# Attention: scores of a unit issued ahead of both pieces of the maxima beside it

### What is the reference?

```python
# x: (8, 1024, 256), 16 heads of 16; then a feed-forward with fp4 rounding, 256 -> 704 -> 256
xn = (x - mu) / jnp.sqrt(var + 1e-06) * ln_g + ln_b
q, k, v = split(xn @ w_qkv.T + b_qkv)                   # 16 heads
scores = jnp.einsum('bhqd,bhkd->bhqk', q, k) * scale
scores = jnp.where(causal[None, None], scores, -jnp.inf)
probs = jax.nn.softmax(scores / 0.1, axis=-1)
probs = probs * gate
out = jnp.einsum('bhqk,bhkd->bhqd', probs, v)
x = _layernorm(x + (out @ w_out.T + b_out) * 0.1)
...
x = _layernorm(x + _L0_ffn_ref(x, L0_ffn_w_gate, L0_ffn_w_up, L0_ffn_w_down))
```

### Which lines change?

In the loop of TensorE over the units, both pieces beside a unit are now issued behind its scores. Before, the first was issued ahead of them and the second behind. VectorE's and ScalarE's programs are the same; the pieces keep their order among themselves.

```diff
                 for G in range(NGROUP):
                     for u, (s, _) in enumerate(UNITS):
                         to, es = beside(G, u)
-                        for e in es[:1]:
-                            piece(to, e)
                         scores(G, u)
-                        for e in es[1:]:
+                        for e in es:
                             piece(to, e)
                         if G + 2 == NGROUP and u == NUNIT - EARLY + TURN_SLOT:
                             pe.wait_ge(piece_max, NGROUP * NOPS)
```

### What does the profiler show before the change?

One profiled execution on the slowest core, in us unless ns is written; L12 is line 12 of the kernel. 1 busy time (PEld: TensorE's weight loads), 2 busy tenths in 40 slices (PEclk: granted clock), 3 DMA queues, 4 the chain that ended last, 5 costly groups with the idle time before them and its releaser, 6 DMA issues. The chain is left out here.

```text
span 1742.6 us, 31255 instructions
## 1 busy us (share of the span) xinstructions
PE 1678.5 (96%) x10436; PEld 953.5 (55%) x10436; DVE 1506.2 (86%) x4770; ACT 981.2 (56%) x1317; POOL 579.9 (33%) x673
## 2 busy tenths in 40 slices
PE   7999999999999999999999999979999999999996
PEld 3555544444444444444444444447777777777775
DVE  7788679889899898898988988559999999999986
ACT  3544457666666667676667667633444444444433
POOL 6766621011011020010201100346455554555542
PEclk9999999999999999999999999989999999999998
DMA  6987656365646455463646452010001000010001
GB/s 194 269 234 212 188 103 98 55 104 80 93 81 94 80 97 85 80 104 62 115 63 110 83 83 69 23 55 13 25 25 48 24 24 24 24 48 24 12 13 36
DMA packets 141807, 141.82 MB, mean 81 GB/s; under 512 B 52710, under 2 KB 106086, under 8 KB 141670
## 3 DMA queue, kind: packets, MB, share of 16 engines
q1 hardware_dynamic: 141676, 140.17, 38.8%
HBM read 87.89 MB, written 42.99 MB: 75 GB/s over the span
## 5 line engine op out<-in xcount | busy, mean ns | idle before, releaser
L385 DVE CUSTOM_DVE_ANT_0 masked<-mx,future 128x512 bf16<-128x512 f32 (+3 forms) x1468 | 735.1, 552 | 90.2 <-PE mx L350 81.4
L1154 ACT ACTIVATE pt<-st 128x1024 f32<-128x1024 f32 (+2 forms) x640 | 578.0, 937 | 255.9 <-PE st L1064 151.5
L1518 PE MATMUL psum<-hold,xqT 128*128 128x352 f32 x1024 | 316.9, 462 | 5.0 <-ACT sg L1591 3.0
L1080 PE MATMUL oo<-pt,vg 128*32 128x512 f32 (+3 forms) x3072 | 300.7, 494 | 0.2 <-ACT pt L1154 0.2
L350 PE MATMUL mx<-hold 96*128 96x512 bf16 (+3 forms) x1084 | 285.1, 329 | 13.7 <-DVE mneg L385 9.5
L1061 PE MATMUL st<-hold 99*128 99x512 bf16 (+3 forms) x1152 | 296.8, 327 | 0.1
L1518 PEld LDWEIGHTS psum<-hold,xqT 128*128 128x128 f32 x1024 | 190.6, 191 | 103.9 <-ACT sg L1591 4.7
L350 PEld LDWEIGHTS mx<-hold 96*128 96x128 bf16 x1084 | 93.7, 97 | 206.7 <-DVE mneg L385 148.5
L1064 PE MATMUL st<-identb,future 128*128 128x128 bf16 x1024 | 195.7, 220 | 0.0
L406 POOL CAST mparts<-mneg 128x32 bf16<-128x32 f32 x32 | 6.8, 212 | 539.3 <-DVE mneg L394 527.6
L1536 PE MATMUL psum<-hold,hT 128*128 128x256 f32 x768 | 177.0, 381 | 0.0
(11 more groups left out here) (133 smaller groups left out, 2123.8 us busy)
## 6 DMA issues: line engine op xcount, KB each, us to landing
hold<-qk_parts SPq DMA_DIRECT2D x288, 128.0 KB, 6.3
qk_parts<-parts SPq DMA_DIRECT2D x128, 192.0 KB, 3.1
attn<-in_x SPq DMA_DIRECT2D x16, 512.0 KB, 5.5
v_gated<-vp SPq DMA_DIRECT2D x16, 512.0 KB, 4.4
vraw<-v_gated SPq DMA_DIRECT2D x32, 256.0 KB, 4.6
attn<-oT SPq DMA_DIRECT2D x256, 32.0 KB
rs<-inverse_sums SPq DMA_DIRECT2D x32, 256.0 KB
hold<-in_x SPq DMA_DIRECT2D x16, 512.0 KB, 4.3
```

The source lines that it names most:

```text
L385: dve.tensor_tensor_reduce(out=env["masked"][:, bank_of(G, e), at:at + w], in0=bank[:, at:at + w], in1=mask, scale=-1.0, scalar=-MASKED, o ...
L1080: mm = pe.matmul(OO[32 * j:32 * j + 32, at:at + w], vg[:, G % VRING, kt, 32 * j:32 * j + 32], pt[:, s % RING, j, 0:w], start=(kt == 0), st ...
L1154: act.activation(pt[:, s % RING, heads[0]:heads[-1] + 1, 0:w], unit(u), ACT.Exp, scale=EXP_SCALE).then_inc(exp_done, 1)
L1518: mm = pe.matmul(psum[:, bank + part, 0:HALF], xqT[:, k, t * P:(t + 1) * P], w[:, k, part * HALF:(part + 1) * HALF], start=(k == 0), stop= ...
```

### How fast was the old version?

| what | value |
|---|---|
| median of 3 runs | 1745.72 us (1744.15 to 1752.5) |
| the profiled execution's own time | 1744.41 us |
| its span in the profile | 1742.6 us |
| TensorE busy | 1678.5 us (96%) |
| VectorE busy | 1506.2 us (86%) |
| ScalarE busy | 981.2 us (56%) |
| GpSimd busy | 579.9 us (33%) |
| mean granted TensorE clock | 0.990 |
| L385 reductions on VectorE, x1468 | 735.1 us busy, 552 ns mean, 90.2 us idle before |
| L350 pieces on TensorE (from `hold`, x1084) | 285.1 us busy, 13.7 us idle before |

### Faster or slower?

Change in run time: +1.4%.

The kernel with the change takes 1769.23 us (median of 4 runs, 1768.35 to 1770.44) against 1747.18 us for the kernel before (4 runs): 22 us more, ratio 1.0135, 95% interval 1.0115 to 1.0155. It is slower.

What follows compares the result with a forecast made beforehand. TensorE was taken to set the pace in attention, with VectorE close behind. Eight steps in each of 32 groups, at 0.04 to 0.1 us, were taken as 14 us slower: 1760 us, from 1734 to 1785.

Steps and rivals of the forecast that it cites:

- That only gaps change: Whole kernel: the change removes no instruction and swaps one piece of maxima with the scores of its unit.
- The gap around the sums: TensorE in attention: from the last piece ahead of the sums to the first behind, 1.22 us grows to 1.66.
- the step priced at 2.76 us: TensorE in attention, two units before the change: four 512-wide pieces, two scores and the sums take 2.76 us.
- The price of a late bank: Attention: fourth piece comes 1.10 us after the first, bank free after 1.14 us; step takes 2.80 instead of 2.76 us.
- The same cost was put on eight steps: In each of 32 attention groups, eight steps lose 0.04 to 0.1 us each: 10 to 26 us, taken as 14.
- The strongest way to the other side: Scores first behind sums cover piece waits, ScalarE starts earlier: 13 us, about 1733 us; chances 0.2 faster, 0.26 same.

### Why the prediction held, and which of its terms were off

The forecast was slower, 1760 us with 1734 to 1785 us as the range; measured were 1769.23 us, against 1747.18 us before. The direction and the cause held; the size was forecast at 14 us and was 22, and two of the terms behind it were wrong.

**The main cause.** The change lengthens the time around each of the sums in which TensorE hands VectorE no piece, by the scores of one unit, one call of `scores` (0.44 us at two heads of 512 columns), and sends two pieces together behind it. TensorE writes pieces (the scores for the row maxima) into three PSUM banks, and VectorE reduces a 512-wide one every 0.61 us. After the longer gap VectorE is behind, and TensorE, which issues in order, stops ahead of the second piece of a pair until a bank is free. Waits for these banks rose from 0.83 to 1.68 us in a group of attention (one batch and four heads, one of 32), and the group from 28.24 to 29.09 us: 0.85 us both times, some 27 us in 32 groups. From the first sums to the last the profiles have 25.9 us more. The Trainium skill, page "PSUM — Partial Sum Buffer", section "Engine vs sequencer instructions", says that matmuls start and complete in program order; the trace agrees, as the sums (the product of the exponentials and the values) behind the waiting piece start only at 942.37 us, 0.74 us after its pair began.

**That only gaps change** held: 31255 instructions in both, a reduction at 551 against 552 ns, the full clock from 300 to 1100 us in both, and VectorE busy 684.43 instead of 709.00 us there.

**The gap around the sums** was forecast to grow from 1.22 to 1.66 us. The growth is in the trace: from the start of the sums to the first reduction it was 1.53 us before and 1.97 us after. The gap itself is wider than forecast, 1.31 and 1.76 us between the starts of the pieces around the sums at 921.22 us before and 942.37 us after, because 0.31 us and not 0.22 us pass from the last piece to the sums (920.91 to 921.22). So the step priced at 2.76 us took 2.83 us already before. Two of the eight sums of a group have three steps and take 1.44 us instead of 1.00 us, which the forecast left out. Four runs tell this gap from its neighbours. With a piece put back ahead of the scores only in the 8 units of a group that follow sums, the loss was gone (ratio 0.9989 to the kernel before, 0.9979 to 0.9999), though ten other units kept their pairs; pairs that don't follow sums cost nothing on balance. With only those 8 units changed from the kernel before, the loss was 35 us (1.0201, 1.0184 to 1.0219). With both pieces ahead of the scores everywhere, so that a piece does follow the sums but scores come ahead of them, the loss was that of the change (1.0147, 1.0122 to 1.0172): the gap is as long, whichever side the scores are on. With reductions that read half of their columns, and so leave out half of the keys, the order cost 3.5 us instead of 22 (1721.78 against 1718.26 us): without a busy VectorE a gap costs little.

**The price of a late bank was mis-sized.** The sum put the fourth piece 1.10 us after the first and the bank free at 0.53 + 0.61 = 1.14 us, a wait of 0.04 us. In the stretch of the timeline that was read after the change, the first piece went out at 940.76 and the fourth's weights were loaded at 942.04, 1.28 us later: the reduction holds the bank for its 0.69 us, not for the 0.61 us from one to the next, and some 0.06 us pass until the load. The fourth piece was 0.2 us late instead of 0.04. The whole stretch is then one chain: 1.00 us of sums, 0.44 us of scores, 0.53 us from the first piece to its reduction, 0.75 us until the bank is free and the weights load, 0.33 us to the next sums, together 3.05 us against 2.83 us before. The forecast had 2.80 against 2.76 us.

**The same cost was put on eight steps, where three stretches pay.** 10 to 26 us came from eight steps at 0.04 to 0.1 us. Measured over the eight stretches between sums, the growth was 0.08, 0, 0.27, 0, 0, 0.18, 0.05 and 0.28 us. The 0.27 us is the stretch whose four pieces are all 512 wide, directly behind pieces with two and four small reductions; the other two are the stretches with four units, where VectorE has eight or seven pieces to reduce between sums. Three of the others show nothing at all: their pieces are narrower or fewer, or mask matmuls in their scores give the bank time; no run separates these reasons. The two errors went opposite ways, so it is luck that the sum came out nearer than its terms; it missed by 8 us.

**The strongest way to the other side** was that a piece directly behind the sums holds up the scores while VectorE is behind, and that scores first would cover this wait. Such waits existed, but not behind the sums: there the piece started 1.00 us after the sums did (918.39 to 919.39), just as the scores do now (939.32 to 940.32). Of the 0.83 us of waits in a group before, 0.34 us stood ahead of a unit's first piece, always behind a piece of the unit before. With the change 0.03 us are left ahead of first pieces, as that argument has it, but the waits ahead of second pieces grew from 0.39 to 1.54 us (the rest, 0.10 and 0.11 us, stand ahead of the turn of the maxima). ScalarE gained nothing: its instructions on L1152 took 577.9 us and waited 268.8 us, against 578.0 and 255.9 us before.

**What the waits' rows could have misled to.** After the change a new row of 105.8 us tells that weight loads of the scores wait for ScalarE, beside 3.9 us before. It isn't the cause: with cheap reductions the row is 122.1 us and the order costs 3.5 us, and with both pieces ahead of the scores there is no such row from 300 to 1100 us and the loss is the same. The row of pieces waiting for VectorE misleads as well: it fell from 183.5 to 88.2 us with the change, while the time rose. A weight load's idle time runs while the matmuls of the sums do, and the distances between the starts of matmuls show what was really lost.

What stays open: why every fourth group waits longer (4.00 instead of 3.04 us in one stretch after the change), and why changing only the units behind sums costs 0.25 us more in a group than changing all. A fourth bank for the pieces would test the same cause from the other side. It wasn't tried: the Trainium skill, page "PSUM — Partial Sum Buffer", section "Terms", has eight banks of 2 KiB in each partition, and the kernel's tiles (three for pieces, four for scores, one for the sums) take them all. No run here shows that limit.

### What carries over to other kernels?

Where one in-order engine feeds a second that is nearly as busy (here 99.05 against 90.90 us in 100), look for the longest stretch of its stream without food for the other, and set the pieces so that they end and begin right at that stretch: one directly ahead of the long block, one directly behind it. Elsewhere the order was free here; pairs placed in the units away from the sums cost nothing on balance. Price the wait for a ring of buffers by the full time that the consumer holds one and the hand-back (here 0.69 + 0.06 us), not by its rate (0.61 us), and read the loss from the distances between starts, since busy shares and the idle time of weight loads hide it.

### What did the runs show of the hardware?

TensorE's busy share hides waits: with 25.9 us more in attention, its busy time in the page rose from 1678.5 to 1693.9 us with the same instructions. A 512-wide piece stands in the rows for 0.38 us although the next can start 0.22 us after it, so two of them stand as 0.60 us back to back and as 0.81 us with a wait between them (at 941.63). And a reduction's time is far from proportional to its columns: at half the columns its mean went from 552 to 353 ns, so as an estimate each of these instructions carries some 150 ns that don't depend on its width (2 x 353 - 552 = 154). The single rows agree: 0.69, 0.42 and 0.29 us at 512, 256 and 128 columns. About half of that is hidden when reductions follow each other, as the starts are then 0.61, 0.34 and 0.21 us apart.
